# Last batch of a fused attention and feed-forward block: banks, buffers and slots of the closing steps

**Profiler page.** The page is one execution under the profiler, slowest core; times in us unless marked ns, Lnnn a source line. Parts: engine busy times, 40 slices in busy tenths (PEclk is TensorE's granted clock), DMA queues, the critical chain, the costliest instruction groups (busy, mean ns, idle before and its releaser), DMA issues. The chain is left out here.

```text
span 417.7 us, 9420 instructions
## 1 busy us (share of the span) xinstructions
PE 386.4 (93%) x2988; PEld 228.6 (55%) x2988; DVE 344.8 (83%) x1368; ACT 283.2 (68%) x595; POOL 206.5 (49%) x408
## 2 busy tenths in 40 slices
PE   8776999999999999999999999999999989998975
PEld 5343744555545655566556555556556645544644
DVE  2696599899989899889988898989988898876344
ACT  2422686877688767877688767876797768765523
POOL 4752355454555474375546456346446544455330
PEclk9985899999999999999999999999999999999997
DMA  4885345444533644363544454364346343210000
GB/s 162 123 208 184 129 144 193 156 157 156 177 123 131 207 149 149 130 212 104 200 153 158 148 166 141 130 205 155 121 136 220 108 152 104 77 28 26 2 27 26
DMA packets 47148, 57.22 MB, mean 137 GB/s; under 512 B 4283, under 2 KB 40875, under 8 KB 47099
## 3 DMA queue, kind: packets, MB, share of 16 engines
q1 hardware_dynamic: 46347, 55.90, 41.3%
q10 hardware_dynamic: 592, 0.39, 0.6%
q0 software_dynamic: 160, 0.33, 0.4%
HBM read 28.91 MB, written 25.69 MB: 131 GB/s over the span
## 5 line engine op out<-in xcount | busy, mean ns | idle before, releaser
L1019 DVE CUSTOM_DVE_ANT_0 sq<-sq,causal 128x256 f32<-128x256 f32 (+3 forms) x512 | 237.3, 516 | 30.4 <-PE sq L525 29.5
L800 ACT ACTIVATE probs<-st 128x384 f32<-128x384 f32 (+1 forms) x384 | 193.2, 529 | 80.6 <-PE st L492 77.3
L525 PE MATMUL sq<-k_stack,q_stack 96*128 96x256 bf16 (+3 forms) x512 | 135.1, 307 | 11.1 <-DVE max_row L1019 4.4
L492 PE MATMUL st<-q_stack,k_stack 99*128 99x128 bf16 (+3 forms) x512 | 132.9, 302 | 2.5 <-ACT probs L800 2.1
L525 PEld LDWEIGHTS sq<-k_stack,q_stack 96*128 96x128 bf16 x512 | 47.0, 99 | 80.1 <-DVE max_row L1019 35.6
L549 PE MATMUL po<-probs,v_ones 128*32 128x512 f32 (+1 forms) x992 | 86.0, 442 | 0.9 <-POOL probs L1310 0.5
L1310 POOL TENSOR_SCALAR_AFFINE_SELECT probs<-probs 128x512 f32<-128x512 f32 x128 | 79.3, 639 | 10.2 <-ACT probs L800 10.2
L1019 DVE DVE_READ_ACCUMULATOR2_ANT max_row<- 128x1 f32 x512 | 71.9, 140 | 0.0
L492 PEld LDWEIGHTS st<-q_stack,k_stack 99*128 99x128 bf16 x512 | 48.5, 98 | 23.8 <-ACT probs L800 9.3
L1295 POOL TENSOR_SCALAR shift<-max_row 128x16 bf16<-128x16 f32 x32 | 8.3, 259 | 103.4 <-DVE max_row L1019 103.4
L1322 POOL TENSOR_TENSOR parts<-rest,parts 128x512 bf16<-128x512 f32 x30 | 34.7, 1158 | 9.6 <-ACT parts L863 9.6
(11 more groups left out here) (146 smaller groups left out, 436.1 us busy)
## 6 DMA issues: line engine op xcount, KB each, us to landing
stacks_dram<-parts SPq DMA_DIRECT2D x30, 384.0 KB, 3.1
q_stack<-stacks_dram SPq DMA_DIRECT2D x30, 384.0 KB
k_stack<-stacks_dram SPq DMA_DIRECT2D x30, 384.0 KB
stacks_dram<-parts SPq DMA_DIRECT2D x30, 256.0 KB, 3.4
stacks_dram<-parts SPq DMA_DIRECT2D x30, 128.0 KB, 4.4
x_res<-in_x_dram SPq DMA_DIRECT2D x8, 256.0 KB, 5.0
x_in<-in_x_dram SPq DMA_DIRECT2D x7, 256.0 KB, 5.1
out_dram<-y SPq DMA_DIRECT2D x7, 256.0 KB, 2.3
```

The source lines that it names most:

```text
L492: last = nc.tensor.matmul(st_bank[n % ST][:, at:at + N - kb * P], lhsT=k_stack[0:SHIFTED, pg, h, kb * P:(kb + 1) * P], rhs=q_stack[0:SHIFT ...
L525: last = nc.tensor.matmul(sq_bank[n % SQ][:, at:end], lhsT=q_stack[0:STACK, g, h, qb * P:(qb + 1) * P], rhs=k_stack[0:STACK, g, h, 0:(qb + ...
L800: nc.scalar.activation(probs[:, gg % 2, h, lo:hi], st_bank[n % ST][:, 0:hi - lo], ACT.Exp, scale=SCALE).then_inc(st_read, 1)
L1019: last = nc.vector.tensor_tensor_reduce(out=row, in0=row, in1=causal[:, N - (qb + 1) * P:N], scale=1.0, scalar=LOWEST, op0=ALU.add, op1=AL ...
```

**Old kernel.**

- time, median of three: 419.31 us (418.65 to 423.36)
- the profiled execution's own time: 419.42 us
- its span: 417.7 us
- TensorE busy: 386.4 us (93%)
- VectorE busy: 344.8 us (83%)
- ScalarE busy: 283.2 us (68%)
- GpSimd busy: 206.5 us (49%)
- mean granted TensorE clock: 0.974

**Task.**

```python
h = _layernorm(x) * (1 + ca) + sa
x = x + ga * attention(h, Wq, Wk, Wv, Wo)       # causal softmax, 16 heads of 16 channels
h = _layernorm(x) * (1 + cb) + sb
x = x + gb * ffn(h, W_r, W_k, W_v, mu_r, mu_k)
# ffn, with prev = h shifted by one token:
xr = mu_r * h + (1 - mu_r) * prev
xk = mu_k * h + (1 - mu_k) * prev
out = sigmoid(xr @ W_r.T) * (square(relu(xk @ W_k.T)) @ W_v.T)
```

**Modification.** Of the last batch but one, the feed-forward products (`R`, `KV`) go from slots 397 to 398 to slots 409 and 410, behind the last score tile and behind the last batch's `pv_b`; `KT` goes from slot 395 to slots 399 and 401. On the other engines their readers follow: tanh to slot 412, the gating to 413, the final sum `y` on GpSimd to 417. Since that sum still reads `x1`, the last batch keeps its own residual in the input buffer `x_in`. The second half of the last attention output goes into a bank of the `sq` ring and no longer into a spare bank, and the transposes of `o_tok` into a bank of the `st` ring. The last group's shift rows (`shift_rows` on GpSimd) are due at offset 13 and no longer 10. The `FIN_` tables, the offsets of the last groups' masks, products and copies, and some slots of batches 6 and 7 get other numbers. The lookup of the tables is rewritten with the same content, and so are the tables of the first two batches.

```diff
 LATE_PE = {
-    "OB1": (90,), "WO": (95, 96, 97, 97), "H2T": (104,), "KT": (107, 107), "R": (109, 110), "KV": (109, 110),
+    "OB1": (91,), "WO": (95, 96, 96, 97), "H2T": (104,), "KT": (111, 113), "R": (121, 122), "KV": (122, 122),
 }
-LATE_ACT = {"OB1": 91, "R": 109}
+LATE_ACT = {"OB1": 95, "R": 124}
 LATE_DVE = {
-    "x1": 99, "stats1_a": 99, "stats1_b": 100, "aggr1": 100, "norm1_a": 103, "norm1_b": 103, "H2T": 106,
-    "KT": 107, "KV": 115,
+    "x1": 99, "stats1_a": 99, "stats1_b": 101, "aggr1": 101, "norm1_a": 103, "norm1_b": 103, "H2T": 105,
+    "KT": 113, "KV": 125,
 }
-LATE_POOL = {"std1": 104, "wo": 59, "wv": 85, "y": 120}
-LATE_SP = {"x_res": 66, "store": 114}
-LAST_DVE = {"OB0": 66}
-LAST_POOL = {"wo": 64, "wv": 68}
-LAST_SP = {"x_res": 46}
+LATE_POOL = {"std1": 103, "wo": 58, "wv": 83, "y": 129}
+LATE_SP = {"x_res": 63, "store": 119}
+LAST_DVE = {"OB0": 58}
+LAST_POOL = {"wo": 66, "wv": 78}
+LAST_SP = {"x_res": 56}
 FIN_PE = {
-    "pv_a": -3, "pv_b": 0, "turn_0": 1, "ob_0": 2, "pv_c": 1, "wo_0": 2, "turn_1": 2, "wo_1": 3, "ob_1": 3,
-    "wo_2": 3, "wo_3": 3, "h2_0": 7, "keys_0": 7, "h2_1": 7, "r_0": 8, "keys_1": 9, "kv_0": 11, "r_1": 12,
-    "kv_1": 15,
+    "pv_a": -5, "pv_b": 0, "turn_0": 2, "ob_0": 5, "pv_c": 2, "wo_0": 5, "turn_1": 7, "wo_1": 7, "ob_1": 7,
+    "wo_2": 7, "wo_3": 7, "h2_0": 7, "keys_0": 12, "h2_1": 12, "r_0": 17, "keys_1": 12, "kv_0": 18, "r_1": 20,
+    "kv_1": 22,
 }
 FIN_ACT = {
-    "feat_0": 2, "copy_1": 4, "feat_1": 5, "h2T_0": 6, "shift_0": 7, "relu_0": 8, "h2T_1": 9, "shift_1": 11,
-    "tanh_0": 11, "relu_1": 11, "tanh_1": 11,
+    "feat_0": 4, "copy_1": 4, "feat_1": 4, "h2T_0": 11, "shift_0": 19, "relu_0": 12, "h2T_1": 18, "shift_1": 19,
+    "tanh_0": 22, "relu_1": 19, "tanh_1": 22,
 }
 FIN_DVE = {
-    "copy_0": 1, "norm_0": 1, "norm_1": 2, "x1_0": 3, "stats_0": 3, "x1_1": 3, "stats_1": 3, "apply_0": 3,
-    "apply_1": 3, "mix_0": 8, "square_0": 9, "mix_1": 11, "square_1": 11, "end_0": 12, "end_1": 19,
+    "copy_0": 0, "norm_0": 0, "norm_1": 6, "x1_0": 7, "stats_0": 7, "x1_1": 7, "stats_1": 7, "apply_0": 7,
+    "apply_1": 7, "mix_0": 17, "square_0": 18, "mix_1": 19, "square_1": 19, "end_0": 24, "end_1": 24,
 }
-FIN_POOL = {"mask_0": -5, "mask_1": -1, "mask_2": 1, "mask_3": 3, "std_0": 3, "std_1": 4}
+FIN_POOL = {"mask_0": -4, "mask_1": -2, "mask_2": 2, "mask_3": 5, "std_0": 6, "std_1": 11}
-PV_END = {3: (33, 39, 40), 2: (32, 34, 39), 1: (None, None, None)}
-MASK_END = {3: (32, 34, 34, 41), 2: (30, 34, 36, 37), 1: (None, None, None, None)}
-COPY_END = {3: 41, 2: 40, 1: None}
-OT_END = {3: 47, 2: 47, 1: None}
+PV_END = {3: (33, 40, 40), 2: (34, 35, 41), 1: (None, None, None)}
+MASK_END = {3: (30, 33, 37, 39), 2: (30, 32, 37, 38), 1: (None, None, None, None)}
+COPY_END = {3: 44, 2: 40, 1: None}
+OT_END = {3: 45, 2: 46, 1: None}
+CHAIN_END = {1: 13}
+MT_END = {1: 16}
+SHIFT_END = {1: 17}
...
-        turn_bank, ob_bank, wo_bank = (sq_bank[(len(sq_seq) + i) % SQ] for i in range(3))
-        po_of = (po_bank, spare[spare_no["KV", B - 2] % 2])
+        turn_bank, wo_bank = (sq_bank[(len(sq_seq) + i) % SQ] for i in (0, 2))
+        ob_bank = st_bank[len(st_seq) % ST]
+        po_of = (po_bank, sq_bank[(len(sq_seq) + 1) % SQ])
-        r_of = (ob_bank, po_of[1])
+        r_of = (spare[spare_no["R", B - 2] % 2], po_of[1])
+        x1_last = x_in
...
-                    pe.wait_ge(read["KV"], B - 1)
+                    pe.wait_ge(sq_read, len(sq_seq) - 1)
...
             def half_ob(hf):
                 pe.wait_ge(o_tok_half, hf + 1)
+                pe.wait_ge(st_read, len(st_seq) - 1)
...
             def half_r(hf):
                 pe.wait_ge(mixed_half, hf + 1)
+                pe.wait_ge(read["R"], B - 1)
...
                 if hf == 0:
                     dve.wait_ge(xres_loaded, 16 * B)
-                    dve.wait_ge(y_done, B - 1)
-                nc.vector.tensor_tensor(x1[:, tiles_of(hf), :],
+                nc.vector.tensor_tensor(x1_last[:, tiles_of(hf), :],
```

More of the change, by code:

```diff
@@ L66 @@
 }
[L68 to L71, removed]
+FIRST_PE = {"V0": (7, 10), "V1": (30, 34), "OB0": (63,)}
+SECOND_PE = {
+    "HT": (-45,), "Q0": (-42, -38), "K0": (-32, -30), "Q1": (-23, -21), "K1": (-10, -9), "V0": (7, 10),
+    "V1": (30, 34), "OB0": (63,),
+}
@@ L72 @@
+FIRST_ACT = {"V0": 12, "V1": 37, "OB0": 64}
+SECOND_ACT = {
+    "HT": -44, "Q0": -38, "Q0_mid": -36, "K0": -30, "K0_mid": -26, "Q1": -21, "Q1_mid": -20, "K1": -9,
+    "K1_mid": -8, "V0": 12, "V1": 37, "OB0": 64,
+}
 FIRST_DVE = {}
-SECOND_DVE = {'Q0': -38, 'K0': -28, 'Q1': -21, 'K1': -9}
+SECOND_DVE = {"Q0": -38, "K0": -28, "Q1": -21, "K1": -9}
 FIRST_POOL = {}
-SECOND_POOL = {'Q0': -36, 'K0': -24, 'Q1': -20, 'K1': -3}
-FIRST_SP = {'stack_2': 10, 'stack_3': 24}
-SECOND_SP = {'save_Q0': -25, 'save_K0': -20, 'save_Q1': -12, 'stack_0': -11, 'save_K1': 1, 'stack_1': -1, 'stack_2': 10, 'stack_3': 24}
+SECOND_POOL = {"Q0": -36, "K0": -24, "Q1": -20, "K1": -3}
@@ L80 @@
+FIRST_SP = {"stack_2": 10, "stack_3": 24}
+SECOND_SP = {
+    "save_Q0": -25, "save_K0": -20, "save_Q1": -12, "stack_0": -11, "save_K1": 1, "stack_1": -1, "stack_2": 10,
+    "stack_3": 24,
+}
 LATE_PE = {
-    "OB1": (90,), "WO": (95, 96, 97, 97), "H2T": (104,), "KT": (107, 107), "R": (109, 110), "KV": (109, 110),
+    "OB1": (91,), "WO": (95, 96, 96, 97), "H2T": (104,), "KT": (111, 113), "R": (121, 122), "KV": (122, 122),
 }
-LATE_ACT = {"OB1": 91, "R": 109}
+LATE_ACT = {"OB1": 95, "R": 124}
@@ L149, in plan, with by_slot @@
         return [{**table, **start}, {**table, **second}] + [table] * (B - 4) + [{**first, **late}, {**first, **last}]
[L151 to L158, removed]
+    def by_slot(tables):
+        slots = {}
         for b in range(B):
@@ L162, in due @@
                 for i, off in enumerate(at if isinstance(at, tuple) else (at,)):
-                    if S - off == UNITS * b:
-                        yield u, b, i
+                    slots.setdefault(UNITS * b + off, []).append((u, b, i))
+        return slots
+    PE_PLAN = plan(PE_AT, LATE_PE, {}, FIRST_PE, SECOND_PE)
+    PE_SLOTS = by_slot(PE_PLAN)
+    ACT_PLAN = plan({u: at for u, at in ACT_AT.items()}, LATE_ACT, {}, FIRST_ACT, SECOND_ACT)
+    ACT_PLAN[B - 1].pop("OB0")
+    ACT_SLOTS = by_slot(ACT_PLAN)
+    DVE_PLAN = plan(DVE_AT, LATE_DVE, LAST_DVE, FIRST_DVE, SECOND_DVE)
+    DVE_SLOTS = by_slot(DVE_PLAN)
+    POOL_PLAN = plan(POOL_AT, LATE_POOL, LAST_POOL, FIRST_POOL, SECOND_POOL)
+    POOL_SLOTS = by_slot(POOL_PLAN)
+    SP_PLAN = plan(SP_AT, LATE_SP, LAST_SP, FIRST_SP, SECOND_SP)
+    SP_SLOTS = by_slot(SP_PLAN)
+    def due(tables, S):
+        return tables.get(S, ())
     def fin_due(table, S):
@@ L185, in build @@
             st_seq["p2", S - LAG] = len(st_seq)
-        if group_due(MT_AT, S) is not None:
-            st_seq["MT", group_due(MT_AT, S)] = len(st_seq)
+        if group_due(MT_AT, S, MT_END) is not None:
+            st_seq["MT", group_due(MT_AT, S, MT_END)] = len(st_seq)
         if S < UNITS * B:
@@ L195, in build @@
     for S in range(END + 1):
-        spare_seq += [(u, b) for u, b, i in due(PE_PLAN, S) if i == len(PE_PLAN[b][u]) - 1]
+        spare_seq += [(u, b) for u, b, i in due(PE_SLOTS, S) if i == len(PE_PLAN[b][u]) - 1]
         if 0 <= S - GATE_AT < GATES:
@@ L459, in _ @@
             for S in range(END + 1):
-                if group_due(SHIFT_AT, S) is not None:
-                    load_shifts(group_due(SHIFT_AT, S))
-                for what, b, _ in due(SP_PLAN, S):
+                if group_due(SHIFT_AT, S, SHIFT_END) is not None:
+                    load_shifts(group_due(SHIFT_AT, S, SHIFT_END))
+                for what, b, _ in due(SP_SLOTS, S):
                     if what == "x" and b >= 2:
@@ L759, in _ @@
                     p2_tile(S - LAG)
-                if group_due(MT_AT, S) is not None:
-                    shift_turn(group_due(MT_AT, S))
+                if group_due(MT_AT, S, MT_END) is not None:
+                    shift_turn(group_due(MT_AT, S, MT_END))
                 if group_due(OT_AT, S, OT_END) is not None:
@@ L767, in _ @@
                         pv_blocks(gg, kbs)
-                for u, b, piece in due(PE_PLAN, S):
+                for u, b, piece in due(PE_SLOTS, S):
                     spare_unit(u, b, piece)
@@ L943, in _ @@
                     exp_tile(S - LAG)
-                if group_due(MT_AT, S) is not None:
-                    shift_copy(group_due(MT_AT, S))
+                if group_due(MT_AT, S, MT_END) is not None:
+                    shift_copy(group_due(MT_AT, S, MT_END))
                 gg = group_due(COPY_AT, S, COPY_END)
@@ L950, in _ @@
                     gate_read(S - GATE_AT - 1)
-                for what, b, _ in due(ACT_PLAN, S):
+                for what, b, _ in due(ACT_SLOTS, S):
                     if at_start(what[0:2], b):
@@ L1137, in half_stats @@
                 for a in range(TT)[tiles_of(hf)]:
-                    last = nc.vector.bn_stats(stats[:, 1, a, :], x1[:, a, :])
```

(13 more changed lines are left out.)

**Predicted.** The prediction took TensorE's in-order stream to bound the last 40 us, then a serial walk through four engines after the last score tile. Sum: 419.3 - 0.7 - 0.5 + 0.5 = 418.6 us, between 416.8 and 420.2.

**Effect.** New time over old: 1.0085, so slower.

The kernel after takes 423.21 us (median of 20 runs, 422.05 to 427.76) against 419.34 us before (20 runs, 418.48 to 423.6): ratio 1.0085, 95% interval 1.0059 to 1.0110, so 3.6 us slower by the ratio (which is not one of medians) and 3.9 us by the medians. The profiled execution took 423.54 us, its span is 421.8 us.

A forecast was written before the change was run, and what follows sets the result against it.

The forecast's parts named there:

- R and KV of batch 6 moved and not removed: Around the last score tile: 2.91 us of products return ahead of pv_c, filling only idle time there; 0.7 us won.
- the last score tile comes 2.9 us sooner: On TensorE's chain: with R and KV gone ahead of it, last score tile, exponential and masks come about 2.9 us sooner.
- The shift rows and the slots around them: Shift rows on GpSimd taken three slots later: TensorE's 0.49 us wait for a mask goes, 0.5 us won.
- The closing order: Closing feed-forward: r_0 behind keys_1 no longer fills the wait for second-half features and lies on the path; some 0.5 us lost.
- The readers on the other engines: Tanh, gating and y of batch 6 fall into idle time of ScalarE, VectorE and GpSimd; nothing charged.
- The way to 421 us that the prediction named: Before pv_c the 2.91 us return in full, score tiles not closing up (1.0); reordered feed-forward adds 0.85: about 421 us.

**Why the prediction was wrong.**

The forecast was 418.6 us, a little faster, with a range of 416.8 to 420.2 us. The kernel takes 423.2 us, 3.9 us more than before and outside that range. In what follows, pv_c is the last product of probabilities and values of the last batch, and the close is what comes behind it: its serial steps end with the feed-forward products in two halves, _0 and _1 (transposes h2, products keys, r and kv).

**The main cause.** TensorE's clock is at half (1.2 GHz) for 10.2 us of the close and was for 3.4 us before. It falls in or soon after the 1.8 us in which TensorE waits for the last batch's normalisation. Then the new closing order, with r_0 behind keys_1, makes TensorE wait 0.66 us for features ahead of keys_1, and keys_1, r and kv of both halves follow at half clock. With matmuls whose result is not used in these waits the clock stayed at full, and the kernel after took 419.8 us, 3.4 us less by the medians; the kernel before gained only 1.1 us from the same. Of the 3.9 us between the two, 1.3 us are left when both are filled. Ten executions of each fix this only roughly (2.6 us are left by the ratios); the profiles give 4.2 us unfilled and 1.4 us filled, and in them keys_0 falls from 2.08 to 1.13 us where the granted clock rises from 0.50 to 1.00.

**R and KV of batch 6 moved and not removed: right, but the gain was mis-sized.** The prediction said that these 2.9 us of products only move from ahead of the last score tile to ahead of pv_c, and that they fill 0.7 us of idle time there. They took 2.87 us on the path again, and TensorE had 42.2 us of work up to pv_c in both kernels. The idle time behind the last score tile went from 0.43 us to none, so 0.4 us were won and not 0.7. The forecast that the last score tile comes 2.9 us sooner did not hold: counted from the transposes of h2 of batch 6 it came 1.4 us sooner, since other work of TensorE had moved into that stretch (10.96 us busy, against 12.46 before). Put back alone, with the other new slots kept, these products gave 424.1 us, 0.8 us more than the kernel after in four executions. So they are not what made it slow; what their move gives in the slots of the kernel before was not measured.

**The shift rows and the slots around them: wrong.** The prediction gave 0.5 us for masks that no longer stand behind GpSimd's wait for the row maximum. GpSimd still waited 2.39 us for it. The wait of 0.49 us for a mask went, and so did one of 0.45 us for a copy, but waits of 0.34 and 0.63 us for other masks came, and one of 0.86 us for the copy of the transposed output, which had been moved four slots later on ScalarE and for which the prediction had no term. Ahead of the transposes of h2 the idle time of TensorE grew from 1.93 to 3.32 us, by 1.4 us, where 0.5 us less was forecast. No run put these slots back cleanly, so which of them brought how much is read from the waits and not measured. In all, pv_c ends 1.1 us later where 1.2 us sooner was forecast.

**The closing order: the step that failed most.** The prediction put it at "some 0.5 us back", since r_0 no longer fills a wait, and had no term for the clock. At full clock, with the waits filled, the closes of the two kernels differ by 0.27 us. At the clock of this stretch 0.5 us was far too low: unfilled, the closes took 14.19 and 17.28 us, 3.1 us apart. With the old order alone put back, the kernel took 421.2 us, 2.0 us less; with the new order alone put in, the kernel before took 421.0 us, 1.2 us more. The page before had shown a mean clock of 0.7 in its last slice, and keys_1 at 1.93 us beside keys_0 at 1.13 us with the same shape. The 0.85 us of r_0 that the prediction read was itself at half clock (four such products took 0.45 us at full).

**The readers on the other engines: right.** Tanh, gating and the sum y of batch 6 (0.68 us on VectorE, 1.26 us on GpSimd) cost nothing that shows: with them back at their old places, together with the products, the close took 17.08 us, against 17.28.

**The way to 421 us that the prediction named: right in its direction, by another road.** It had the moved products cost 1.0 us and the order 0.85 us. Neither is what the runs show; the clock is missing there too.

The sum that the profiles give: idle time 1.4 us more ahead of the transposes of h2, 0.1 us more up to the last score tile and 0.4 us less behind it, so 1.1 us ahead of pv_c; 0.3 us for the closing steps at full clock; and 2.8 us more at half clock (17.28 - 13.47 = 3.8 us after, 14.19 - 13.20 = 1.0 us before). That is 4.2 us by profiles, and 3.9 us by medians.

Not settled is what lengthens the half clock. Of the 3.1 us lost in the close, the order accounts for 1.2 us (put in) to 2.0 us (put back); the rest goes with a clock that fell sooner after the wait of 1.8 us began in the kernel after (1.4 us) than before (4.1 us). The kernel before with only its closing order changed had the same instructions up to that point and fell at 2.8 us, so the moment varies for reasons that these runs do not show, and each kernel has one profile.

The Trainium skill, page "TensorE: Matmul & The Clock Gate", section "HAM oscillation — how this bites in real kernels", tells of a kernel whose short bursts of matmuls are parted by waits of some 3 to 5 us for DMA: in each wait the clock falls back, and the next burst starts throttled. The traces agree in part, and at a shorter wait: the clock fell in or behind the 1.8 us in all six profiles without fillers and in neither filled one, but in three of the six the next burst still started at full clock (two transposes in 0.44 us, against 0.69 us in the others).

**What to carry to other kernels.**

In a serial close, where TensorE waits for other engines between short bursts, look at the granted clock in stretches of a microsecond before pricing a reordering: a closing order that put a wait of 0.66 us between two bursts cost 0.3 us at full clock and 1.2 to 2.0 us with the clock that followed. Eleven matmuls whose result is not used, put into these waits, gave 1.1 us in the one kernel and fourteen gave 3.4 us in the other, and such a run shows how much of a difference hangs on the clock. A duration read from rows at half clock is not a price at full clock, nor the other way round. Where slots of many engines have been fitted together, putting back a part of them can be slower than either whole: two such mixtures took 424.1 and 424.6 us in four executions each, against 419.3 and 423.2 us for the two wholes.

**What the runs showed of the hardware.**

- In six of six profiles without fillers TensorE waited 1.8 us, worked for 0.4 to 0.7 us and waited 0.66 us, and the clock fell to half between 1.0 and 4.1 us after the first wait began, in three of them within that wait. With eight bf16 matmuls of 512 columns (1.89 us) in the first wait and three more (0.81 us) in the second it stayed at full in both filled kernels.
- The same keys (four f32 matmul instructions of 256 columns) took 1.13 us at full and 2.08 us at half clock, and four of 128 columns with another weight each 0.45 us and 0.85 us.
- With a wait of 0.66 us ahead of keys_1, half clock lasted 10.2 us in the kernel after, and 6.8 us with r_0 in the place of that wait. The same exchange in the kernel before took it from 6.8 us (with the wait) to 3.4 us.
